# Sixty-four unread products of the identity in six waits of TensorE in a two-layer perceiver block

**Profiler page.** One profiled execution on the slowest core, in us unless ns is written; L12 is line 12 of the kernel. 1 busy time (PEld: TensorE's weight loads), 2 busy tenths in 40 slices (PEclk: granted clock), 3 DMA queues, 4 the chain that ended last, 5 costly groups with the idle time before them and its releaser, 6 DMA issues.

```text
span 998.6 us, 30527 instructions
## 1 busy us (share of the span) xinstructions
PE 954.4 (96%) x13153; PEld 704.7 (71%) x13153; DVE 690.2 (69%) x871; ACT 588.8 (59%) x1404; POOL 368.8 (37%) x405
## 2 busy tenths in 40 slices
PE   6999999999999999999999999867979998989998
PEld 6666666666666666666666666556967876879998
DVE  3788888888888888888888887831035553357886
ACT  5666666666666666666666666512146662236664
POOL 2354444444444444444444443400023335013332
PEclk9999999999999999999999999986989999789999
DMA  6110000000000000000000000099058888207992
GB/s 217 30 32 15 22 22 24 24 24 24 24 24 24 24 24 24 24 24 24 24 24 24 24 4 3 3 382 358 4 197 268 278 273 305 81 1 256 335 327 101
DMA packets 78294, 97.79 MB, mean 98 GB/s; under 512 B 21584, under 2 KB 56672, under 8 KB 78176
## 3 DMA queue, kind: packets, MB, share of 16 engines
q1 hardware_dynamic: 77088, 94.40, 29.1%
q10 hardware_dynamic: 1088, 1.57, 0.4%
HBM read 95.42 MB, written 0.13 MB: 96 GB/s over the span
## 4 chain that ended last, share of the span: by engine, by line
PE 87%; issue 4%; DVE 3%; POOL 2%; DMA 2%; ACT 1%; SPq 1%; ACTq 0%; DVEq 0%; POOLq 0%
PE ps L354 28%; PE ps L377 17%; PE ps L387 9%; PE ps L361 7%; PE ps L1480 6%; PE ps L1088 3%; PE ps L987 3%; PE ps L1497 2%; PE ps L1501 2%; PE ps L1498 2%; PE ps L1077 1%; PE ps L1079 1%; PE ps L1078 1%; POOL m_w_lo L1463 1%; DMA m_shared_w<-in_m_sw 1%
## 5 line engine op out<-in xcount | busy, mean ns | idle before, releaser
L535 ACT ACTIVATE probs<-ps,x_peak 128x512 f32<-128x512 f32 (+1 forms) x400 | 270.2, 680 | 176.8 <-DVE x_peak L598 166.3
L598 DVE TENSOR_REDUCE x_peak<-ps 128x2 f32<-128x1024 f32 (+1 forms) x200 | 237.0, 1186 | 93.4 <-PE ps L377 93.4
L617 DVE STREAM_TRANSPOSE probsT<-probs 128x1024 f32<-128x1024 f32 (+1 forms) x200 | 242.9, 1215 | 12.9 <-ACT probs L535 12.4
L377 PE MATMUL ps<-keys,qT 64*32 64x512 f32 (+1 forms) x3200 | 195.3, 584 | 2.3 <-ACTq L541 1.6
L354 PE MATMUL ps<-ctxT_hi,wk_hi 128*128 128x512 f32 (+1 forms) x400 | 163.1, 408 | 0.8 <-ACT keys L525 0.8
L354 PE MATMUL ps<-ctxT_lo,wk_hi 128*128 128x512 f32 (+1 forms) x400 | 155.1, 388 | 0.0
L777 POOL TENSOR_SCALAR vals<-vals_t,x_side 128x512 f32<-128x512 f32 (+1 forms) x100 | 152.1, 1538 | 7.4 <-PEq L401 4.5
L354 PE MATMUL ps<-ctxT_hi,wk_lo 128*128 128x512 f32 (+1 forms) x400 | 154.3, 386 | 0.0
L354 PEld LDWEIGHTS ps<-ctxT_hi,wk_hi 128*128 128x128 f32 x400 | 75.5, 189 | 73.6 <-issue 39.8
L525 ACT COPY keys<-ps 128x512 f32<-128x512 f32 (+1 forms) x200 | 110.6, 579 | 28.2 <-PE ps L354 20.3
L743 POOL TENSOR_TENSOR ctxT_lo<-ctx_raw,ctxT_hi 128x512 fp32r<-128x512 f32 x48 | 61.8, 1287 | 135.7 <-ACT ctxT_hi L521 135.7
(11 more groups left out here) (250 smaller groups left out, 1307.7 us busy)
## 6 DMA issues: line engine op xcount, KB each, us to landing
m_w<-in_m_w SPq DMA_DIRECT2D x32, 1024.0 KB, 7.7
ctx_raw<-in_ctxT SPq DMA_DIRECT2D x24, 512.0 KB, 3.7
ctx_two<-in_ctxT SPq DMA_DIRECT2D x24, 512.0 KB, 4.0
ctx_one<-in_ctx SPq DMA_DIRECT2D x24, 512.0 KB, 5.0
x_shrinkT<-x_shrink SPq DMA_DIRECT2D x384, 1.0 KB, 1.7
f_h1T<-in_f_h1T SPq DMA_DIRECT2D x1, 4096.0 KB, 18.1
f_h2T<-in_f_h2T SPq DMA_DIRECT2D x1, 4096.0 KB, 27.9
m_shared_w<-in_m_sw SPq DMA_DIRECT2D x2, 1024.0 KB, 7.8
```

The lines of the kernel that those rows point to most:

```text
L377: i = pe.matmul(m.ps[32 * j:32 * (j + 1), 2 * (t % 2) + odd, 0:nt * P], m.qT[rows, 4 * group + j, qs], m.keys[slot][rows, 4 * group + j, 0 ...
L535: i = act.activation(m.probs[t % 2][:, odd, 0:nt * P], m.ps[:, 2 * (t % 2) + odd, 0:nt * P], ACT.Exp, bias=m.peak[slot][:, 1, 2 * (t // 4) ...
L598: dv.tensor_reduce(m.peak[slot][:, 1, cs, t % 4], m.ps[:, 2 * (t % 2):2 * (t % 2) + 2, 0:nt * P], AX.X, ALU.min).then_inc(s["dve" if t == ...
L617: i = dv.transpose(m.probsT[slot][:, cs, 0:4 * nt, t % 4 * 32:t % 4 * 32 + 32], m.probs[t % 2][:, :, 0:nt * P].rearrange("p c (b k) -> p c ...
```

**Starting point.**

- time, median of 3 runs: 999.71 us (999.46 to 1000.55)
- the profiled execution's own time: 1000.53 us
- its span, first to last instruction: 998.6 us
- mean granted TensorE clock: 0.973
- TensorE busy: 954.4 us (96%)
- VectorE, ScalarE, GpSimd busy: 690.2, 588.8, 368.8 us
- DMA: 97.79 MB, mean 98 GB/s
- chain that ended last: PE 87%, issue 4%, DVE 3%, POOL 2%, DMA 2%, ACT 1%

**Task.**

```python
x = x + _L0_xattn_ref(_layernorm(x), ctx_1024, ...)  # 128 queries against 12544 keys, 16 heads
x = x + _L0_attn_ref(_layernorm(x), ...)             # self attention, 16 heads of 16, 4 key heads
x = x + _L0_ffn_ref(_layernorm(x), ...)              # gated, then two 1024x1024 layers, then back to 256
x = x + _L1_xattn_ref(_layernorm(x), ctx_1024, ...)  # bidirectional attention over the 12544 rows
x = x + _L1_attn_ref(_layernorm(x), ...)             # causal self attention, 16 heads of 64
x = x + _L1_ffn_ref(_layernorm(x), ...)              # router, one shared and 16 routed experts, all computed
```

```python
def _layernorm(x, axis=-1, eps=1e-05):
    m = jnp.mean(x, axis=axis, keepdims=True)
    v = jnp.var(x, axis=axis, keepdims=True)
    return (x - m) / jnp.sqrt(v + eps)
```

**Change tried.** A new function has TensorE multiply the identity with itself, 128x128 in float32, a given number of times into the first 128 columns of one PSUM bank. Nobody waits for these products and nobody reads them; they wait for nothing themselves and stand in TensorE's program ahead of a wait: 16, 9, 11, 7 and 10 ahead of the transposes of the normalized tile of the five later stages, and 11 behind the scores of the first self attention, ahead of the wait for its first exponential. The rest of the kernel is as it was.

```diff
--- before.py
+++ after.py
@@ -277,6 +277,12 @@
     return m
 
 
+def spare_products(pe, m, bank, count):
+
+    for _ in range(count):
+        pe.matmul(m.bank(bank)[:, 0:P], m.ident[:, :], m.ident[:, :], start=True, stop=True, skip_group_check=True)
+
+
 def layer_norm_tensor(pe, m, s, n, bank):
     pe.wait_ge(s["xn_ready"], n("xn_ready"))
     for k in range(DK):
@@ -858,6 +864,7 @@
 
 
 def attn0_tensor(pe, m, s, n):
+    spare_products(pe, m, 7, 16)
     layer_norm_tensor(pe, m, s, n, 5)
     pe.wait_ge(s["a0_weights"], 64)
     pe.wait_ge(s["xnT_ready"], n("xnT_ready"))
@@ -880,6 +887,8 @@
             if g == A0_KV - 1:
                 t.then_inc(s["a_scores_full"], 1)
 
+    spare_products(pe, m, 7, 11)
+
     def outputs(j):
         pe.wait_ge(s["a_pT_kept"], n("a_pT_kept"))
         for g in range(A0_KV):
@@ -961,6 +970,7 @@
 
 
 def ffn0_tensor(pe, m, s, n):
+    spare_products(pe, m, 7, 9)
     layer_norm_tensor(pe, m, s, n, 5)
     pe.wait_ge(s["f_up"], 32)
     pe.wait_ge(s["xnT_ready"], n("xnT_ready"))
@@ -1318,6 +1329,7 @@
     for g in range(4):
         pe.matmul(m.bank(4 + g), m.ident_r[:, :], m.causal[:, :].unsqueeze(1).to_broadcast([P, 4, P]),
                   start=True, stop=False, skip_group_check=True)
+    spare_products(pe, m, 3, 7)
     layer_norm_tensor(pe, m, s, n, 3)
     pe.wait_ge(s["a1_weights"], 64)
     pe.wait_ge(s["xnT_ready"], n("xnT_ready"))
@@ -1465,6 +1477,7 @@
 
 
 def moe_tensor(pe, m, s, n):
+    spare_products(pe, m, 5, 10)
     layer_norm_tensor(pe, m, s, n, 6)
     pe.wait_ge(s["m_small"], 96)
     pe.wait_ge(s["xnT_ready"], n("xnT_ready"))
```

**Outcome.** Change in run time: -1.5%.

The kernel with the change takes 982.89 us (981.09 to 986.21, 4 runs) where the kernel before took 999.59 us (998.26 to 1000.55) beside it. The medians differ by 16.7 us, 1.7%; the ratio on record is 0.985, 95% interval 0.982 to 0.988, so the kernel is faster by more than the noise. The forecast was 986.7 us, range 981 to 993.

A forecast was written before the change was run, and what follows sets the result against it. Behind the first cross attention, TensorE waits in a chain of short stages, then runs at half clock. Terms -2.8, -4.5, -1.8, -1.7, -2.8 and +0.6 us for overruns, together -13, gave 986.7 us, range 981 to 993.

The forecast's parts named there:

- The added products cost almost nothing: Waits behind the first cross attention: 64 products at 0.21 us each about fill them, so the added work costs 0 to 1 us.
- overruns: Added products that run past the end of their waits: counted as +0.6 us in the sum.
- First keys and queries of self attention 0: First self attention, 6.0 us at half clock before: full clock was to bring -2.8 us.
- Its outputs and the start of the feed-forward: Outputs of self attention 0 and feed-forward start, 16.1 us busy: at most -8 us, counted -4.5.
- The doubt behind it: Outputs of self attention 0: exponentials come at VectorE's pace and many 17-column products may not hold the clock; -4.5 instead of -8.
- Second cross attention: Its start, 6.6 us: at most -3.3 us, counted -1.8, since a wait for gT_lo stays unfilled.
- First keys of self attention 1: Second self attention: full clock was to bring -1.7 us, the only gain counted for that stage.
- Start of the experts: Start of the experts, 6.5 us: full clock was to bring -2.8 us.
- the strongest way to the other side: Products do not hold the clock, run at 0.43 us each and overrun every wait: about 1008 us; chance of slower 0.03.

**Why the forecast held in time and direction, and missed one term.**

**The cause.** The change makes the kernel 16.7 us faster because TensorE keeps its full clock, 2.4 GHz, through the short stages behind the first cross attention. In the profiled executions it spent 54.4 us there at the lower clock of 1.2 GHz before and 10.2 us after; 44.2 us less, at most half of which can come back as time, and 17.2 us did. The control shows that it is the clock: with 64 products of one column in the same places the waits were filled alike (2.6 us of waiting for the normalized tile in both), but the clock fell again (in the profiled execution from 657.2 us and, for over 23 us, from 670.8 us; mean clock 0.969 to 0.971 in seven of ten executions), and the kernel took 1001.8 us against 998.9 us. The Trainium skill, "TensorE: Matmul & The Clock Gate", Part 1, says that the throttled state is the default and that activity releases it. The traces agree, with only 0.50 and 1.00 as lasting levels, if the very start is judged by what products took. There, in the kernel before, the column still reads 1.00, but 16 matmuls of 128 columns took as long as 16 of the same shape at 0.50:

```profile
7.24 3.75 PE L369 MATMUL ps<-xnT,x_wq 128*128 128x128 f32 x16 [0.67 <-DMA x_wq<-in_x_wq]
660.05 3.75 PE L868 MATMUL ps<-xnT,a_wkT 128*128 128x128 f32 x16 [0.55 <-ACT xnT L289]
```

Sixteen of that shape at 1.00 took 1.95 us, in the run with five products in one place.

**The added products cost almost nothing.** This held where the clock is high: the 16 products took 3.74 us in a wait of 3.9 us (3.4 us had been counted for them). The sum allowed 0.6 us for overruns, and they were 1.3 us: 0.4 us for the 11 products ahead of the first exponential, and 0.95 us for the 9 ahead of the feed-forward. The latter run at half clock. From the trace after (start us, us, what):

```profile
676.68 2.07 PE L917 MATMUL ps<-a_woT,a_oT 128*128 128x256 f32 x4 [0.46 <-ACT a_oT L943]
678.54 3.77 PE L283 MATMUL ps<-ident 128*128 128x128 f32 x18
680.74 0.41 DVE L305 TENSOR_SCALAR xn<-x_even,mv,rstd 128x256 f32<-128x256 f32 x1 [0.67 <-POOL rstd L311]
682.15 0.38 PE L289 MATMUL ps<-ident,xn 128*128 128x128 f32 x2
```

The tile is normalized at 681.15 us, but TensorE is busy with products that nobody reads until 682.1. A filler that is sized for full clock is twice as long when the clock is low.

**First keys and queries of self attention 0, forecast 2.8 us:** 2.5 us. Right.

**Its outputs and the start of the feed-forward, forecast 4.5 us less the overruns:** 5.2 us with the overruns in it. So the net term was 1.3 us too small. The doubt behind it, that the 17-column products may not hold the clock, was half right: the clock was held through the outputs to 675.1 us, then fell for 6.8 us.

**Second cross attention, forecast 1.8 us:** 0.8 us. The clock fell anyway, 2.4 us after the transposes of the tile began. Between them lies the unfilled wait of 1.8 us for `gT_lo`, the likely cause, which no run tested. The stretch at half clock shrank from 6.8 to 3.4 us. Half of 3.4 would be 1.7 us, but once TensorE is faster here GpSimd's subtraction for the low parts sets the pace:

```profile
733.54 1.27 POOL L1279 TENSOR_TENSOR c1T_lo<-ctx_two,c1T_hi 128x512 fp32r<-128x512 f32 x1 [6.77 <-ACT c1T_hi L1160]
734.96 0.47 PE L1087 MATMUL ps<-c1T_hi,gT_hi 128*128 128x512 f32 x1 [0.85 <-POOL c1T_lo L1279]
```

The wait for it is 1.5 us in two pieces, where it was 0.7 us in one.

**First keys of self attention 1, forecast 1.7 us:** 1.63 us. **Start of the experts, forecast 2.8 us:** 3.14 us. Both right for this pair of traces.

**What was luck.** The five terms and the overruns, forecast at 13.0 us together, measured 13.3 us. Part of this is errors that cancel: self attention 0 with the start of the feed-forward gave 1.0 us more than forecast, the second cross attention 1.0 us less. The lengths at half clock also differ between traces where the stage's own program is the same. The start of the experts without added products was at 0.50 for 6.8 us in the kernel before, but for 3.4 us with only the first three groups and also with only five products in the second self attention. The start of the second cross attention without added products had 6.8 us before and 10.2 us with only the 7 products later on. So agreement of single terms within 0.3 us says less than it seems. The price of the strongest way to the other side, products that do not hold the clock and overrun every wait, was put at about 1008 us, a little low: 64 products of 0.43 us less 17.0 us of waits is 10.5 us, so about 1010 us.

**The step that failed** is a term that the sum did not have: the outputs and the projection of self attention 1. The forecast counted 1.7 us for the whole second self attention, which is what its first keys are worth. In the profile before, the outputs and the projection ran at half clock for 10.2 us, but that stretch was not among those read for the forecast, and no product was put there. They gave 4.45 us (3.46 and 0.99), which is more than the 3.8 us between the forecast of 986.7 and the 982.9 us measured; the result stayed inside the range only because the range was wide enough for a missing term.

With only the 7 products at the start of the same stage, more than 15 us earlier, the kernel took 993.99 us against 998.88 us, and in the profiled execution the outputs ran at full clock. But they are not the only way: 5 products put instead into the wait of 1.2 us just ahead of these outputs gave 993.83 us, with the first keys still partly at half clock. All four of those executions had a mean clock of 0.976 to 0.979, and none of the seven of the kernel before beside them had more than 0.973. So filling the idle time ahead of the outputs can save their clock. But that idle time alone does not settle the matter: with the 7 products at the start the same wait of 1.2 us was still there, and the outputs ran at 1.00. Nor does the stage's own program. Without the 7, but with the three earlier groups, four of ten executions took 985.4 to 987.7 us and six 991.6 to 994.4 us; the profiled one, of 985.4 us, kept the clock in the outputs, while the profiled one with all groups but the 7 lost it there, with the same program in that stage. The Trainium skill, "TensorE: Matmul & The Clock Gate", Part 1, says that the window in which the chip watches TensorE's activity runs free and does not start anew with the kernel. These two traces fit that, but they do not isolate it, as the two kernels differ ahead of this stage.

The forecast rested on one execution of the kernel before. The mean clocks suggest that most executions of the kernel before lost it there too (28 of the 32 that ran beside the experiments had 0.969 to 0.974, where the profiled one has 0.973; the other four, at 0.976 to 0.979, took 992.4 to 996.0 us), but only the profiled one shows the place.

**What stays open:** how 7 products at the start can keep the clock of outputs 15 us later. The place was seen in two executions, one with the 7 alone and one with the whole change. Of the other twelve only the mean clock is known, and one of them, 986.21 us with the whole change, had 0.991 where the profiled one had 0.995, so it lost the clock somewhere for several us more. The 7 products bring the stage's work 1.6 us forward and let it begin at full clock; which of the two matters was not separated.

**What to carry to other kernels.**

Where a profile shows the granted clock at 0.50 behind a wait of a few microseconds, add up the busy time of TensorE at 0.50, over all such stretches, those with no product among them too: half of it is about the most that unread products in the waits can return, and less where another engine sets the pace at full clock. The products must be full ones: those of one column filled the waits as well and gained nothing by the medians. Size a filler at full clock to end before the awaited data, and treat a place that may be reached at half clock as a wait of half the length. Look at the mean clock of several executions before calling a stretch fast or slow: one trace shows only one placement of the clock's changes, and the gain of a single stage, read from one pair of traces, is no surer than that.

**What the hardware showed that was not expected.**

- The kernel before varies by up to 9.4 us, 992.41 to 1001.84 us in 25 executions, and the mean granted clock goes with it: all of these under 996.1 us had 0.976 or more, all above 997.7 us 0.974 or less. A gain of a few microseconds on this kernel needs many executions on both sides.
- One short wait can cost far more than itself: filling 1.2 us of idle time gave 5.9 us by the medians, although TensorE had as much to do as before and 1.1 us more.
- The one-column products, each loading the full identity as weights, took about as long as the full ones at either clock: the last 10 took 2.29 us at full clock where 10 products of 128 columns took 2.40 us, and the 9 ahead of the feed-forward took 3.84 us at half clock where those of 128 columns took 3.77 us. The first 16, among which the clock fell, took 4.77 us.
- The column of the granted clock reads 1.00 at the very start of the profile, where matmuls take as long as at 0.50 later (3.75 us for 16 in both places). The mean granted clock leaves these first microseconds out, in both kernels alike.
